# Causal and full attention on one core: one wait per PE step, a score ring that runs on over rounds, and another order of the causal blocks

### What is the reference?

```python
# layer 1: causal attention with a residual and a layer norm
scores = einsum('bhqk,bhsk->bhqs', q, k) / sqrt(16)
scores = where(tril(ones((S, S))), scores, -inf)
attn_out = einsum('bhqs,bhsk->bhqk', softmax(scores), v)
x = layernorm(x + einsum('hdv,bhsv->bsd', o_w, attn_out))
# layer 2: full attention and the experts' sum, from the same x
attn = einsum('bqhd,bkhd->bhqk', q, k) / sqrt(16)
attn_out = einsum('bhqk,bkhd->bqhd', softmax(attn), v)
...
x = layernorm(x + attn_out + moe_out)
```

### What was edited?

There are four parts. (1) PE waits once per quad: ahead of the scores of halves 2n+3 and 2n+4 it waits until ACT has done both halves of quad n. Before, half 2n+3 waited for half 2n alone. (2) The score ring runs on over round ends: three rounds are written out in one loop pass (TURNS = 3), as three rounds' halves are a multiple of 3, and the first quad of the next round comes ahead of the last transposition of this one (EARLY = 1). (3) The causal quads have a new order, in which the diagonal blocks of a query tile stand among full blocks of the next; `start` and `stop` of the sums, and the waits for loads, follow the first and last quad of each tile in that order. (4) The transposition of a finished tile follows one quad after its last, and DVE's order of masks, copies and divisions is laid out by quads to match.

```diff
--- before.py
+++ after.py
@@ -64,20 +64,14 @@
 MARGIN = 1 + 1 / 64
 NSC = 3
 NPR = 8
+TURNS = 3
+EARLY = 1
 N_BLOCKS = B * NT
 
 
 def at(r, per, c):
 
     return (r + 1) * per + c
-
-
-def before(u, n, ring):
-
-    if u >= ring:
-        return u - ring + 1
-    last = max(v for v in range(n) if v % ring == u % ring)
-    return last + 1 - n
 
 
 def rounds(k, engine, n):
@@ -670,10 +664,27 @@
 
     nc, ps = k.nc, k.ps
     causal = layer == 1
-    quads = [(t, kb) for t in range(NT) for kb in range((t + 1) * SUB if causal else NKB)]
+    def causal_order():
+
+
+        below = [[(t, kb) for kb in range(t * SUB)] for t in range(NT)]
+        edge = [[(t, kb) for kb in range(t * SUB, (t + 1) * SUB)] for t in range(NT)]
+        out = [edge[0][0], edge[0][1], below[1][0], below[1][1], edge[0][2], below[1][2], edge[0][3], below[1][3]]
+        for s in range(SUB):
+            out += [edge[1][s], *below[2][2 * s:2 * s + 2]]
+        for s in range(SUB):
+            out += [edge[2][s], *below[3][2 * s:2 * s + 2]]
+        for s in range(SUB):
+            out += [edge[3][s], below[3][2 * SUB + s]]
+        return out
+
+    quads = causal_order() if causal else [(t, kb) for t in range(NT) for kb in range(NKB)]
     NQ = len(quads)
     NH = 2 * NQ
+    assert TURNS * NH % NSC == 0 and NH % NPR == 0
+    first_quad = [min(n for n, (t, _) in enumerate(quads) if t == u) for u in range(NT)]
     last_quad = [max(n for n, (t, _) in enumerate(quads) if t == u) for u in range(NT)]
+    first_of_chunk = [min(n for n, (_, kb) in enumerate(quads) if kb // SUB == c) for c in range(NT)]
 
     last_of_chunk = [max(n for n, (_, kb) in enumerate(quads) if kb // SUB == c) for c in range(NT)]
     R = B * NG
@@ -799,39 +810,37 @@
                 pe.sem_inc(o_turned, NT)
                 pe.wait_ge(ones_set, 2)
 
-                def scores(r, u):
+                def scores(r, turn, u):
 
                     n, half = u // 2, u % 2
                     t, kb = quads[n]
                     w0 = off(t, kb)
-                    if kb == 0 and half == 0:
+                    if n == first_quad[t] and half == 0:
                         pe.wait_ge(q_loaded[t], at(r, 16 * NQD, 16 * NQD))
-                    if t == (kb // SUB if causal else 0) and kb % SUB == 0 and half == 0:
+                    if n == first_of_chunk[kb // SUB] and half == 0:
                         pe.wait_ge(kv_loaded[kb // SUB], at(r, 16 * NKD, 16 * NKD))
-
-                    pe.wait_ge(probs_ready, at(r, NH, before(u, NH, NSC)))
+                    sc = 2 * ((turn * NH + u) % NSC)
                     for e in range(2):
                         rows = slice(e * PAIR, e * PAIR + ROWS + 1)
-                        last = nc.tensor.matmul(ps[:, 2 * (u % NSC) + e, w0:QT], kst[rows, half, kb * P:(kb + 1) * P],
+                        last = nc.tensor.matmul(ps[:, sc + e, w0:QT], kst[rows, half, kb * P:(kb + 1) * P],
                                                 qst[rows, half, t * QT + w0:(t + 1) * QT], start=True, stop=True)
                     last.then_inc(scores_ready, 1)
 
                 def values(r, n):
                     t, kb = quads[n]
                     w0 = off(t, kb)
-                    if kb == 0:
+                    if n == first_quad[t]:
 
                         pe.wait_ge(o_read, at(r, OSTEPS * NT, OSTEPS * (t - 1)))
-                    pe.wait_ge(probs_ready, at(r, NH, 2 * n + 2))
                     if causal and kb >= SUB * t:
                         pe.wait_ge(masked, at(r, 2 * NKB, 2 * kb + 2))
                     for j in range(G):
                         last = nc.tensor.matmul(ps[32 * j:32 * j + VW, 6 + t % 2, w0:QT], vt[:, kb, j, :],
                                                 prob[:, (2 * n + j // 2) % NPR, j % 2, w0:QT],
-                                                start=kb == 0, stop=n == last_quad[t])
+                                                start=n == first_quad[t], stop=n == last_quad[t])
                     last.then_inc(pv_done, 1)
 
-                def turn(r, t):
+                def o_turn(r, t):
 
                     pe.wait_ge(o_copied, at(r, NT, t + 1))
                     for s in range(SUB):
@@ -839,32 +848,41 @@
                                                    k.ident[:, :])
                     last.then_inc(o_turned, 1)
 
-                def ahead(r, u, final):
+                def ahead(r, turn, u, final):
 
                     if u < NH:
-                        scores(r, u)
+                        scores(r, turn, u)
                     elif not final:
-                        scores(r + 1, u - NH)
-
-                def round_of(r, final):
-                    for n in range(NQ):
-
-                        ahead(r, 2 * n + NSC, final)
-                        if n + 1 < NQ:
-                            ahead(r, 2 * n + NSC + 1, final)
-                        values(r, n)
-                        t, kb = quads[n]
-                        if t and kb == 1:
-                            turn(r, t - 1)
-
-                    ahead(r, NH + NSC - 1, final)
-                    turn(r, NT - 1)
+                        scores(r + 1, (turn + 1) % TURNS, u - NH)
+
+                def step(r, turn, n, final=False):
+
+
+
+                    pe.wait_ge(probs_ready, at(r, NH, 2 * n + 2))
+                    for half in range(2):
+                        ahead(r, turn, 2 * n + NSC + half, final)
+                    values(r, n)
+                    if n - EARLY in last_quad:
+                        o_turn(r, last_quad.index(n - EARLY))
+
+                def rest_of_round(r, turn, final=False):
+                    for n in range(EARLY, NQ):
+                        step(r, turn, n, final)
 
                 for u in range(NSC):
-                    scores(0, u)
-                with rounds(k, mybir.EngineType.PE, R - 1) as r:
-                    round_of(r, False)
-                round_of(R - 1, True)
+                    scores(0, 0, u)
+                for n in range(EARLY):
+                    step(0, 0, n)
+                with rounds(k, mybir.EngineType.PE, R // TURNS) as i:
+                    for turn in range(TURNS):
+                        r = TURNS * i + turn
+                        rest_of_round(r, turn)
+                        for n in range(EARLY):
+                            step(r + 1, (turn + 1) % TURNS, n)
+                        o_turn(r, NT - 1)
+                rest_of_round(R - 1, 0, True)
+                o_turn(R - 1, NT - 1)
 
             @block.scalar
             def _(act):
@@ -873,17 +891,20 @@
                 nc.scalar.activation(warm[:, :], k.eps[:, 0:1], ACT.Exp).then_inc(warmed, 1)
                 act.wait_ge(warmed, 1)
 
-                with rounds(k, mybir.EngineType.Activation, B) as b:
-                    for g, n, half in ((g, n, half) for g in range(NG) for n in range(NQ) for half in range(2)):
-                        r, (t, kb) = b * NG + g, quads[n]
-                        w0 = off(t, kb)
-                        u = 2 * n + half
-
-                        act.wait_ge(pv_done, at(r, NQ, (before(u, NH, NPR) + 1) // 2))
+                def round_of(r, turn):
+                    for u in range(NH):
+                        w0 = off(*quads[u // 2])
+
+                        act.wait_ge(pv_done, at(r, NQ, (u - NPR) // 2 + 1))
                         act.wait_ge(scores_ready, at(r, NH, u + 1))
-                        sc = 2 * (u % NSC)
+                        sc = 2 * ((turn * NH + u) % NSC)
                         nc.scalar.activation(prob[:, u % NPR, :, w0:QT], ps[:, sc:sc + 2, w0:QT],
                                              ACT.Exp, scale=SCALE).then_inc(probs_ready, 1)
+
+                with rounds(k, mybir.EngineType.Activation, R // TURNS) as i:
+                    for turn in range(TURNS):
+                        round_of(TURNS * i + turn, turn)
+                round_of(R - 1, 0)
 
             @block.vector
             def _(dve):
@@ -893,12 +914,13 @@
                 dve.sem_inc(o_copied, NT)
                 dve.sem_inc(o_read, OSTEPS * NT)
 
-                def mask_diagonal(r, t):
-
-
-                    for kb in range(SUB * t, SUB * (t + 1)):
+                def mask_edge(r, n):
+
+
+                    t, kb = quads[n]
+                    if causal and kb >= SUB * t:
                         for half in range(2):
-                            u = 2 * quads.index((t, kb)) + half
+                            u = 2 * n + half
                             dve.wait_ge(probs_ready, at(r, NH, u + 1))
                             part = prob[:, u % NPR, :, off(t, kb):off(t, kb) + P]
                             nc.vector.tensor_tensor(part, part, mask[:, :].unsqueeze(1).to_broadcast([P, 2, P]),
@@ -938,17 +960,29 @@
 
                     dve.wait_ge(normed, at(b, SUB * NT, SUB * (t + 1)))
 
-                def group(r, b, g, last):
-                    for t in range(NT):
```

(48 more changed lines are left out.)

### Where does the old version spend its time?

One profiled execution on the slowest core, in us unless ns is written; L12 is line 12 of the kernel. 1 busy time (PEld: TensorE's weight loads), 2 busy tenths in 40 slices (PEclk: granted clock), 3 DMA queues, 4 the chain that ended last, 5 costly groups with the idle time before them and its releaser, 6 DMA issues. The chain is left out here.

```text
span 4026.8 us, 74015 instructions
## 1 busy us (share of the span) xinstructions
PE 3772.8 (94%) x24512; PEld 1526.9 (38%) x24512; DVE 1100.5 (27%) x2838; ACT 3169.9 (79%) x3771; POOL 151.8 (4%) x172
## 2 busy tenths in 40 slices
PE   6649999999999979999989999999999999999998
PEld 5532223233323357878762222222222222222222
DVE  3333222222222258887870000100011000100001
ACT  3338999899998922222219999999999999999998
POOL 2211000000000000000000000000000000000000
PEclk9868999999999989999999999999999999999999
DMA  6663121212212123222221111110011111111110
GB/s 178 203 178 76 47 61 45 62 45 57 55 53 59 30 56 90 71 90 73 82 70 38 31 37 39 49 37 23 25 45 44 37 33 29 41 34 37 33 34 22
DMA packets 255206, 236.58 MB, mean 59 GB/s; under 512 B 156808, under 2 KB 165392, under 8 KB 254928
## 3 DMA queue, kind: packets, MB, share of 16 engines
q1 hardware_dynamic: 251920, 223.49, 21.0%
q0 software_dynamic: 3136, 11.54, 0.9%
HBM read 140.56 MB, written 94.37 MB: 58 GB/s over the span
## 5 line engine op out<-in xcount | busy, mean ns | idle before, releaser
L885 ACT ACTIVATE prob<-ps 128x1024 f32<-128x1024 f32 (+3 forms) x3328 | 2915.2, 1139 | 124.1 <-PE ps L815 119.0
L829 PE MATMUL ps<-prob,v_keys 128*17 128x512 f32 (+2 forms) x13312 | 1700.0, 583 | 32.0 <-DVE prob L904 26.6
L815 PE MATMUL ps<-q_stack,k_stack 49*128 49x512 f32 (+3 forms) x6656 | 1413.9, 473 | 64.6 <-DMA q_stack<-minus_shift 30.7
L815 PEld LDWEIGHTS ps<-q_stack,k_stack 49*128 49x128 f32 x6656 | 597.4, 186 | 1627.1 <-ACT prob L885 1515.5
L948 DVE COPY o_sb<-ps 128x512 f32<-128x512 f32 x128 | 88.5, 692 | 1592.6 <-PE ps L829 1592.6
L829 PEld LDWEIGHTS ps<-prob,v_keys 128*17 128x17 f32 x13312 | 221.7, 95 | 470.0 <-issue 392.3
L904 DVE TENSOR_TENSOR prob<-prob,mask 128x256 f32<-128x256 f32 x512 | 215.0, 441 | 544.8 <-ACT prob L885 539.9
L1371 DVE SCALAR_TENSOR_TENSOR x<-ps,comb,x 128x256 f32<-128x256 f32 x464 | 223.6, 482 | 32.6 <-PE ps L95 12.2
L95 PE MATMUL ps<-we_high,x1t_high 128*128 128x512 f32 x512 | 207.8, 406 | 7.9 <-DVE x L1371 7.9
L95 PE MATMUL ps<-we_low,x1t_high 128*128 128x512 f32 x512 | 202.3, 395 | 0.0
L1228 ACT ACTIVATE x1t_high<-ps 128x512 fp32r<-128x512 f32 x32 | 17.4, 595 | 214.7 <-PE ps L1115 214.7
(11 more groups left out here) (124 smaller groups left out, 2030.1 us busy)
## 6 DMA issues: line engine op xcount, KB each, us to landing
q_parts<-part SPq DMA_DIRECT2D x128, 256.0 KB
k_parts<-part SPq DMA_DIRECT2D x128, 256.0 KB
k_stack<-k_parts SPq DMA_DIRECT2D x256, 128.0 KB, 2.8
q_stack<-q_parts SPq DMA_DIRECT2D x256, 128.0 KB
v_ones<-v SPq DMA_DIRECT2D x128, 136.0 KB, 4.9
v_keys<-v_ones SPq DMA_DIRECT2D x128, 136.0 KB, 2.9
k_stack<-k_parts SPq DMA_DIRECT2D x256, 64.0 KB, 2.6
q_stack<-q_parts SPq DMA_DIRECT2D x256, 64.0 KB
```

The source lines that it names most:

```text
L815: last = nc.tensor.matmul(ps[:, 2 * (u % NSC) + e, w0:QT], kst[rows, half, kb * P:(kb + 1) * P], qst[rows, half, t * QT + w0:(t + 1) * QT] ...
L829: last = nc.tensor.matmul(ps[32 * j:32 * j + VW, 6 + t % 2, w0:QT], vt[:, kb, j, :], prob[:, (2 * n + j // 2) % NPR, j % 2, w0:QT], start= ...
L885: nc.scalar.activation(prob[:, u % NPR, :, w0:QT], ps[:, sc:sc + 2, w0:QT], ACT.Exp, scale=SCALE).then_inc(probs_ready, 1)
```

### How fast was the old version?

| | before |
|---|---|
| time, median of 3 | 4015.31 us (4015.24 to 4018.52) |
| profiled execution | 4028.52 us, its span 4026.8 us |
| mean granted PE clock | 0.965 |
| PE busy | 3772.8 us (94%) |
| ACT busy | 3169.9 us (79%) |
| DVE busy | 1100.5 us (27%) |
| L885 ACT exponentials | x3328, 2915.2 us busy |
| L829 PE value products | x13312, 1700.0 us busy |
| L815 PE scores | x6656, 1413.9 us busy |

### What did the forecast say?

ACT's exponentials were taken to set the pace. Causal: 92 us of waiting less 56 us idle gains 36 us; full: most of 14.6 us less 6 us gains 8 us; 44 us off 4015 gives 3971 us, range 3930 to 4030.

### Faster or slower?

Change in run time: +0.84%.

The changed kernel takes 4051.01 us (median of 4, 4050.51 to 4052.18) against 4016.59 us before (median of 4), a ratio of 1.0084 with a 95% interval of 1.0072 to 1.0096: 34 us slower.

What follows compares the result with a forecast made beforehand.

Steps and rivals of the forecast that it cites:

- 36 us in the causal attention: Causal attention: 92 us of ACT waiting can go, 56 us of idle time comes back, a gain of 36 us.
- 8 us in the full one: Full attention: the running-on ring removes most of 14.6 us of ACT waiting, 64 transpositions give 6 us back.
- the term of 3.5 us per round: Causal attention, new order: ACT idle estimated at 3.5 us in each of 16 rounds, 56 us in all.
- ACT's listed 92 us of waiting in the causal attention: Causal attention before: ACT waits some 92 us of 1125 us, 5.8 us per round, all taken as what can go.
- The four sources that the prediction named: Causal rounds: narrow blocks beside full ones, the single wait, a transposition in a tighter step, division ahead of masks; 3.5 us.
- the two places named: Causal round: DVE's division stands ahead of masks at two places, part of the 3.5 us of ACT idle.
- The start of a round, which was to become cheap: Causal round start: full blocks between tile 0's diagonal ones give ACT work while masks are made; its gap was 2.69 us.
- the estimate of 0.1 us at each of four transpositions: Full attention: 64 transpositions at an estimated 0.1 us each give 6 us back.
- The rival of the prediction, at 4050 us: Causal ACT loses 7.3 us per round, 24 us in all; full loses 0.2 us per transposition, keeps 14.6 us; slower 0.22.

### Why was the prediction wrong?

The prediction was 3971 us, a gain of 44 us: 36 us in the causal attention and 8 us in the full one. The kernel took 4051.0 us against 4016.6 us and lost 34 us. A quad below is the work of one query tile against one block of 128 keys.

**The main cause is the new order of the causal quads.** With the order of before and all else of the change kept, the kernel took 4020.4 us, against 4051.0 us with the change and 4016.6 us before. The order costs 31 us. 21 us of that is the spreading in query tiles 1 to 3 (4030.05 us with it undone), the other 10 us the spreading in tile 0. From one start of ACT's exponentials to the next, a round loses 2.0 us more than with the order of before: 1.4 us more at the narrow blocks of tiles 1 to 3, 1.0 us more at a mask that the new order puts just behind the division of tile 0, and 0.4 us less in the first ten quads.

**Why an order that mixes blocks loses.** ACT sets the pace and PE works ahead of it by three half-quads. A 128-wide diagonal block is 0.56 us of ACT's time and one of width 512 is 1.81 us; PE's product shrinks in the same way (0.41 us against 1.05 us), so in a row the blocks stay nearly matched. At a 128-wide block between full ones PE hands ACT 1.18 us of work and takes 1.52 us to its next scores, as it has the product of the full quad ahead to do; in a row it takes 1.10 us. So ACT loses 0.53 us behind every 128-wide block, four times a round. In the order of before ACT's loss in the last 30 quads of a round was 2.5 us, worked out from start times over 14 rounds; in the changed kernel it is 5.2 us, of which 1.0 us is the mask behind tile 0's division.

**The step that failed is the term of 3.5 us per round.** The prediction let all of ACT's listed 92 us of waiting in the causal attention go and put 3.5 us of idle time per round, 56 us in all, in its place. Measured from start to start, a round of the changed kernel loses 9.4 us of ACT time, where it lost 7.5 us before. The base was too small as well: ACT lost 128 us of the causal part in the profile of before, since the waits view leaves small gaps out and records of narrow exponentials (0.38 us) overlap the next start (0.28 us). The four sources that the prediction named are all there, and were under-priced in sum. Narrow blocks and the full ones behind them lose 4.9 us a round. DVE's copy and division ahead of masks lose most of 3.6 us at the two places named; with the masks put ahead the kernel is 48 us faster. The three transpositions lose 0.7 us. The single wait has a share in the first and the third of these, and with a wait for each half alone the kernel is 20 us faster. The start of a round, which was to become cheap, still loses 4.2 us in its first ten quads where it lost 5.0.

**Masks behind a division at the round's start were not made by the change.** Before, too, DVE divides the last tile of a round ahead of the masks of the next round's first blocks. With masks ahead of divisions the changed kernel takes 4003.15 us, and with the old order as well 3981.43 us, 0.9917 of before (0.9895 to 0.9938). So the change's loss against before is the order, and what kept it from a gain at the round's start was DVE's program, which both kernels have. The second place, behind the division of tile 0, did come with the new order.

**The clock did rise, and that hid part of the loss.** The prediction put ACT's 2.69 us gap at the start of a round down to DVE's masks and to PE at its lower clock, with products of 1.91 us where others take 1.05 us. In the profile of before, the first round left out, the granted clock is at its lower level, 1.2 GHz, for 3.4 to 10.2 us of each round but two; these rounds take 69.1 to 71.4 us, and the two without it 67.6 and 67.7 us. In the changed kernel the causal stretch has a granted clock of 0.99 against 0.95, and its usual round, wholly at 2.4 GHz, takes 71.2 us. So at the same clock it is 3.5 us a round slower than before: ACT then waits for the masks and products themselves. By the Trainium skill, "TensorE: Matmul & The Clock Gate", section "What's actually happening", the array runs at one of two rates, 1.2 and 2.4 GHz; the granted clock of 0.50 where products take 1.91 us and of 1.00 where they take 1.05 us agrees.

**The full attention went as said, in size smaller.** The forecast was a gain of 8 us, 14.6 us less 6 us. The profiled full attention fell by 2 us, from 1898.6 to 1896.8 us. A round fell from 118.7 to 118.1 us. With a wait for each half it falls to 117.3 us, so the rest of the change, the ring of score buffers that runs on over round ends among it, is worth 1.4 us a round and the single wait gives 0.8 us back, twice the estimate of 0.1 us at each of four transpositions. Of the 8.5 us that the 14 rounds between save, 6.7 us are lost in the first (118.2 to 120.5 us) and last (119.0 to 123.4 us). Of the last round, PE and ACT:

```profile
...
3960.70 4.84 ACT L901 ACTIVATE prob<-ps 128x1024 f32<-128x1024 f32 x5
...
3967.57 3.91 ACT L901 ACTIVATE prob<-ps 128x1024 f32<-128x1024 f32 x4 [2.03 <-issue]
...
3969.80 1.91 PE L838 MATMUL ps<-prob,v_keys 128*17 128x512 f32 x8
...
3972.53 1.94 ACT L901 ACTIVATE prob<-ps 128x1024 f32<-128x1024 f32 x2 [1.05 <-PE ps L825]
...
```

ACT stops at 3965.5 us with no releaser in the profile ("issue") for 2.03 us, PE's next product takes 1.91 us, at the lower clock, and ACT waits 1.05 us more. This is the round that is written out behind the loop. A cause is not shown; a late fetch of instructions is a guess, and all that speaks for it is that the instruction queue q8 has 193 packets against 39.

**The other side had been seen.** The rival of the prediction, at 4050 us, had ACT lose 7.3 us per round through narrow blocks and masks behind the division. Its time fits to 1 us, partly by chance: its own terms give 4052 us, with 24 us lost in the causal part (30 us in the profiles) and some 13 us in the full attention, which lost none. The 3.5 us per round taken instead rested on no row.

### What carries over to other kernels?

Where one engine runs only a few buffers ahead of the pacing one, try keeping pieces whose costs shrink together in a row: here a step of the feeding engine beside a narrow block was 1.52 us and the work that it handed on 1.18 us. That more buffers would have covered this is likely, but no run shows it. Before moving work so that a helper engine's product comes in time, put the helper's own program in the order of deadlines: here putting the masks of a round's first two quads ahead of a copy and a division, and the other divisions one quad later, was worth 39 to 48 us, more than the 31 us between the two orders of the blocks. And measure an engine's loss from start to start against its fastest pace, not by the listed waits.

### What did the runs show of the hardware that was not expected?

PE's busy time and its clock said the opposite of the result: busy time fell by 167.5 us and the mean granted clock rose by 0.009 while the kernel became 34 us slower. The Trainium skill, "Perfetto Trace Analysis", section "Identifying the Most-Contended Engine", calls matmul busy time a poor measure of headroom; these numbers agree. In the full attention four full score matmuls issued together span 0.73 us, where two and two with a wait for ACT between span 0.92 us (before, at 2600.04 us); 0.19 us for each of the 1024 quads of the full attention is 195 us, of the 226.5 us by which the scores' busy time fell. Nothing of it was work saved: the number of matmuls is the same.

The loop's back edge can cost: with a wait for each half and three rounds written out, PE stood 3.3 us at it in the full attention, and its next products took 1.91 us, at the lower clock (0.52 granted from 2475.6 to 2478.6 us). With one wait per quad it did not stand there. No run shows the cause.
